# Loading a float32 image row by row into its padded plane and normalising it there

## The diff under test

The packed buffers X go. XN becomes two planes, one for each parity of the image number; the DMA writes the 56 floats of each image row to their place in the plane (rows 57 floats apart), and the normalisation reads and writes the same elements. An image comes as two halves of 28 rows, each as one DMA for each t. For image n+2 the upper half is requested in step 4 of image n, after all of image n has been normalised, and the lower half in step 0 of image n+1, after all products of image n. The border of the planes is set to zero in three small memsets instead of one of the whole plane. The pieces of the statistics are taken in the order in which they arrive. The 16 bit buffers of the last image lie in the free plane and in a new buffer MIX, and its chunk 3 shares the buffer of chunk 1.

```diff
+PIECE_ORDER = (0, 1, 4, 5, 2, 3, 6, 7)
+QROWS = H * KT // PIECES
...
-        X = sb("X", [P, 2, KT, PIX])
         X1 = sb("X1", [P, 2, KT, NB * WIDE])
-        XN = sb("XN", [P, KT, FLAT])
+        XN = sb("XN", [P, 2, KT, FLAT])
...
+        MIX = sb("MIX", [P, 2, 4, KT, WIDE + 2], F16)
...
+        def image_rows(parity, t, first, count):
+
+            return pixels_of_one(XN[:, parity, t, WP * (first + 1) + 1:WP * (first + count + 1) + 1])
...
-            def load_image(src, parity):
+            def load_half(src, parity, half, loaded):
+
+                rows = H // 2
                 for t in range(KT):
-                    sp.dma_start(X[:, parity, t, :], src[:, t, :]).then_inc(x_loaded[t], 16)
-
-            for i in range(2 * KT):
-                t, half = divmod(i, 2)
-                part = slice(half * PIX // 2, (half + 1) * PIX // 2)
-                sp.dma_start(X[:, 0, t, part], x_dram[0, :, t, part]).then_inc(first_loaded[i], 16)
+                    sp.dma_start(image_rows(parity, t, rows * half, rows),
+                                 src[:, t, rows * W * half:rows * W * (half + 1)].rearrange("p (r c) -> p r c", c=W)
+                                 ).then_inc(loaded[KT * t + half], 16)
+
+            for half in range(2):
+                load_half(x_dram[0], 0, half, first_loaded)
...
             sp.dma_start(WRAW, conv_w).then_inc(convw_loaded, 16)
-            load_image(x_dram[1], 1)
+            for half in range(2):
+                load_half(x_dram[1], 1, half, x_loaded)
...
+                    if j == 0 and im.after and later(im.n):
+
+                        src = image(x_dram, im.n + 1)
+                        sp.wait_ge(prod_done, im.n * NB * TAPS)
+                        load_half(src, 1 - im.parity, 1, x_loaded)
...
-                    if j == NB - 2 and im.after2:
+                    if j == NB - 3 and im.after2:
 
                         sp.wait_ge(xn_ready, (im.n + 1) * NB)
-                        load_image(image(x_dram, im.n + 2), im.parity)
+                        load_half(image(x_dram, im.n + 2), im.parity, 0, x_loaded)
...
-            def x_piece(n, parity, piece):
-
+            def x_piece(n, parity, at):
+
+                piece = PIECE_ORDER[at]
                 t, quarter = divmod(piece, PIECES // KT)
-                if quarter == 0:
-                    act.wait_ge(x_loaded[t], n * 16)
-                size = KT * PIX // PIECES
-                src = X[:, parity, t, quarter * size:(quarter + 1) * size].rearrange("p (a b) -> p a b", a=2)
-                piece_sums(0, src, piece, (n * PIECES + piece) * 2)
+                if quarter % 2 == 0:
+                    act.wait_ge(x_loaded[piece // 2], n * 16)
+                piece_sums(0, image_rows(parity, t, QROWS * quarter, QROWS), piece, (n * PIECES + at) * 2)
...
-                last_reader = (n - 1) * NB + min(b + 1, NB - 1) + 1
-                if later(last_reader):
-                    act.wait_ge(prod_done, last_reader * TAPS)
-                act.activation(pixels(XN[:, :, inner(b)]), rows4(X[:, parity, :, cols_of(b)]), ACT.Identity,
+                act.activation(pixels(XN[:, parity, :, inner(b)]), pixels(XN[:, parity, :, inner(b)]), ACT.Identity,
                                bias=NORM_UP[:, 0, parity, 1:2], scale=NORM_UP[:, 0, parity, 0:1]).then_inc(xn_ready, 1)
```

More of the change, by code:

```diff
@@ L141, in program @@
         STAT = slice(WIDE, WIDE + 2)
-        x_loaded = [sem(f"x_loaded{t}") for t in range(KT)]
+        x_loaded = [sem(f"x_loaded{i}") for i in range(2 * KT)]
         first_loaded = [sem(f"first_loaded{i}") for i in range(2 * KT)]
@@ L260, in pixels_of_one, with rows_of_one @@
             return ap.rearrange("p (r c) -> p r c", c=WP)[:, :, 0:W]
+        def rows_of_one(ap):
+            return ap.rearrange("p (r c) -> p r c", c=W)
         def rows4(ap):
@@ L300, in program @@
         JOINS = STEPS_PER_PART[-1]
[L302 to L306, removed]
+        free_plane = XN[:, 1 - END_PARITY, :, :].rearrange("p t s -> p (t s)").bitcast(F16)
+        per_chunk = 2 * NP * KT * (WIDE + 2)
+        MIXED = [free_plane[:, 0:per_chunk].rearrange("p (h i t s) -> p h i t s", h=2, i=NP, t=KT), MIX]
+        ROW_SUMS = free_plane[:, per_chunk:per_chunk + 2 * KT * WT * KT * P].rearrange("p (u t s) -> p u t s", u=2, t=KT)
         HALF, MINUS_HALF, MINUS = 0, 1, 2
@@ L312, in mixed @@
         def mixed(q, h, i):
-            return MIXED[q][:, h, i, :, 0:WP * CHUNKS[q][1]]
+            return MIXED[q % 2][:, h, i, :, 0:WP * CHUNKS[q][1]]
         def plane_rows(q, a):
@@ L318, in plane_rows @@
             begin = WP * (2 * first + a)
-            one = XN[:, :, begin:begin + WP]
+            one = XN[:, END_PARITY, :, begin:begin + WP]
             return bass.AP(one.tensor, one.offset, [list(one.ap[0]), list(one.ap[1]), [2 * WP, n], list(one.ap[2])])
@@ L387, in _ @@
         def _(pool):
-            pool.memset(XN[:, :, :], 0.0).then_inc(border_ready, 1)
+            planes = XN[:, :, :, :].rearrange("p b t s -> p (b t) s")
+            pool.memset(planes[:, :, WP:WP * (H + 1) + 1].rearrange("p b (r c) -> p b r c", c=1)[:, :, 0::WP, :], 0.0
+                        ).then_inc(border_ready, 1)
+            pool.memset(planes[:, :, 0:WP], 0.0).then_inc(border_ready, 1)
+            pool.memset(planes[:, :, WP * (H + 1) + 1:FLAT], 0.0).then_inc(border_ready, 1)
             pool.memset(HL[:, :, :, :].rearrange("p h t s -> p (h t s)").bitcast(F32), 0.0).then_inc(border_ready, 1)
@@ L439, in tail @@
             def tail():
[L440 to L444, removed]
+                pool.wait_ge(prod_done, END * NB * TAPS)
+                for q in range(2):
+                    pool.memset(MIXED[q][:, :, :, :, WIDE:WIDE + 2].rearrange("p h i t s -> p (h i t) s"), 0.0
+                                ).then_inc(border_ready, 1)
                 for q in range(len(CHUNKS)):
@@ L460, in piece_sums @@
                 for h, func in enumerate((ACT.Identity, ACT.Square)):
-                    junk = JUNK[kind][:, h, :].rearrange("p (a b) -> p a b", a=2)
-                    junk = rows4(junk) if kind else junk
+                    junk = rows4(JUNK[1][:, h, :].rearrange("p (a b) -> p a b", a=2)) if kind else rows_of_one(JUNK[0][:, h, :])
                     if later(before + h - 1):
@@ L481, in x_piece_sum @@
                     act.wait_ge(first_loaded[piece // 2], 16)
-                size = KT * PIX // PIECES
                 if piece >= 2:
                     act.wait_ge(sums_ready[0], 2 * (piece - 1))
-                act.activation(JUNK[0][:, piece % 2, :], X[:, 0, t, quarter * size:(quarter + 1) * size], ACT.Identity,
+                act.activation(rows_of_one(JUNK[0][:, piece % 2, :]), image_rows(0, t, QROWS * quarter, QROWS), ACT.Identity,
                                accum_out=PART[:, 0, 0, piece:piece + 1]).then_inc(sums_ready[0], 2)
@@ L569, in _ @@
             root(0, 0)
-            act.wait_ge(border_ready, 1)
+            act.wait_ge(border_ready, 3)
             normalise(0, 0, 0)
@@ L575, in _ @@
             act.wait_ge(consts_ready, SETUP)
-            act.wait_ge(border_ready, 2)
+            act.wait_ge(border_ready, 4)
             for i in range(WT - 1):
@@ L649, in flatten @@
                     act.wait_ge(prod_done, B * NB * TAPS)
-                act.activation(pixels(XN[:, :, inner(b)]), pixels(X1[:, END_PARITY, :, wide_of(b)]), ACT.Identity,
+                act.activation(pixels(XN[:, END_PARITY, :, inner(b)]), pixels(X1[:, END_PARITY, :, wide_of(b)]), ACT.Identity,
                                bias=NORM_UP[:, 1, END_PARITY, 1:2], scale=NORM_UP[:, 1, END_PARITY, 0:1]).then_inc(flat_ready, 1)
             def high_parts(q):
-                if q == 2:
-                    act.wait_ge(parts_done, NP * KT)
+                if q >= 2:
+                    act.wait_ge(parts_done, NP * KT * (q - 1))
                 if q == 0:
-                    act.wait_ge(border_ready, 5)
+                    act.wait_ge(border_ready, 6)
                 for idx, i in enumerate(PARTS):
@@ L725, in slots_free, with shifted @@
                     dve.wait_ge(added, (g - 1) * SUMS + TPT * row + len(taps))
-            def shifted(j, k, count=1, step=1):
-                one = XN[:, :, tap_of(j, k)]
+            def shifted(parity, j, k, count=1, step=1):
+                one = XN[:, parity, :, tap_of(j, k)]
                 return bass.AP(one.tensor, one.offset, [list(one.ap[0]), [step, count], list(one.ap[1]), list(one.ap[2])])
@@ L741, in products, with last_product @@
                 if row == 0:
-                    dve.tensor_tensor(PROD[:, 0:3, :, :], weights(0, 3), shifted(j, 0, 3), ALU.mult).then_inc(prod_done, 3)
+                    dve.tensor_tensor(PROD[:, 0:3, :, :], weights(0, 3), shifted(parity, j, 0, 3), ALU.mult).then_inc(prod_done, 3)
                 elif row == 1:
-                    dve.tensor_tensor(PROD[:, 3:6:2, :, :], weights(3, 2, 2), shifted(j, 3, 2, 2), ALU.mult
```

(30 more changed lines are left out.)

## The computation

```python
def _L0_conv_ref(x, w1, bn_gamma, bn_beta, bn_mean, bn_var, w2, b2):   # involution
    t = jnp.einsum('bchw,oc->bohw', x, w1)                 # 256 -> 64 channels
    ...                                                    # batch norm with given statistics, relu
    weight = jnp.einsum('bchw,oc->bohw', t, w2) + b2[None, :, None, None]
    weight = weight.reshape(B, GROUPS, 1, KK, H, W)        # 16 groups, 9 taps, per pixel
    xp = jnp.pad(x, ((0, 0), (0, 0), (1, 1), (1, 1)))
    patches = ...                                          # the 9 shifted copies of xp
    return (weight * patches).sum(axis=3).reshape(B, C, H, W)

def _L1_conv_ref(x, weights):                              # 3 x 3 convolution, 256 -> 256
    real_w = weights.reshape(C_OUT, C_IN, K, K)
    scale = jnp.mean(jnp.abs(real_w), axis=(1, 2, 3), keepdims=True)
    ...                                                    # the weights used are scale * sign(real_w)

# _gn: group norm with 32 groups over channels and pixels of one image
x = x + _L0_conv_ref(_gn(x), ...)
x = x + _L1_conv_ref(_gn(x), L1_conv_weights)
```

## Where the time went without the edit

| | before |
|---|---|
| median of 3 runs | 2034.89 us (2033.6 to 2035.11) |
| the profiled execution's own time | 2033.95 us |
| its span in the trace | 2032.1 us |
| PE busy | 1974.3 us (97%) |
| DVE busy | 1814.4 us (89%) |
| POOL busy | 1672.7 us (82%) |
| ACT busy | 1241.7 us (61%) |
| moved by DMA | 108.08 MB in 36162 packets |

### Profiler output for the unedited kernel

The page is one execution under the profiler, slowest core; times in us unless marked ns, Lnnn a source line. Parts: engine busy times, 40 slices in busy tenths (PEclk is TensorE's granted clock), DMA queues, the critical chain, the costliest instruction groups (busy, mean ns, idle before and its releaser), DMA issues.

```text
span 2032.1 us, 33186 instructions
## 1 busy us (share of the span) xinstructions
PE 1974.3 (97%) x10862; PEld 966.0 (48%) x10862; DVE 1814.4 (89%) x2101; ACT 1241.7 (61%) x2120; POOL 1672.7 (82%) x795
## 2 busy tenths in 40 slices
PE   7969999999999999999999999999999999999999
PEld 4434444444444444444444444444444444444455
DVE  6888999898999989999898999989899998999866
ACT  6867575665757567575665757566575765745431
POOL 3689888888888888888888888888888888888861
PEclk9979999999999999999999999999999999999999
DMA  4100202002020200202011020200202011000001
GB/s 182 64 1 19 91 29 91 19 29 93 28 92 28 91 30 28 91 28 92 30 36 80 28 88 28 91 28 28 93 28 91 28 65 54 28 28 28 28 37 55
DMA packets 36162, 108.08 MB, mean 53 GB/s; under 512 B 2960, under 2 KB 30704, under 8 KB 31984
## 3 DMA queue, kind: packets, MB, share of 16 engines
q1 hardware_dynamic: 35952, 105.55, 13.5%
HBM read 54.16 MB, written 51.38 MB: 52 GB/s over the span
## 4 chain that ended last, share of the span: by engine, by line
PE 79%; DVE 9%; issue 7%; ACT 3%; POOL 0%; DMA 0%; SPq 0%; DVEq 0%; ACTq 0%; POOLq 0%
PE PS L1023 60%; PE PS L989 5%; PE PS L1004 4%; PE PS L978 4%; PE PS L1162 3%; PE PS L1048 3%; ACT JUNK_X L465 2%; DVE WZ L777 1%; DVE PROD L742 1%; DVE PROD L744 1%; DVE HL L785 1%; DVE T L770 1%; ACT PS L534 1%; DVE PROD L746 1%; DVE X L792 1%
## 5 line engine op out<-in xcount | busy, mean ns | idle before, releaser
L1023 PE MATMUL PS<-HL,CW 128*128 128x456 f16 (+1 forms) x7560 | 1546.9, 354 | 2.1 <-DVE HL L785 2.0
L436 POOL TENSOR_TENSOR X<-X,PROD 128x912 f32<-128x912 f32 x630 | 1337.5, 2123 | 87.5 <-POOL X L436 44.8
L1023 PEld LDWEIGHTS PS<-HL,CW 128*128 128x128 f16 x7560 | 708.8, 97 | 722.3 <-issue 75.1
L523 ACT ACTIVATE WH<-PS,B,MASK 96x456 f16<-96x456 f32 x336 | 243.6, 725 | 311.5 <-PE PS L989 309.7
L465 ACT ACTIVATE JUNK_X<-X 128x784 f16<-128x784 f32 (+1 forms) x464 | 411.1, 888 | 17.4 <-POOL X L436 10.5
L742 DVE TENSOR_TENSOR PROD<-PS,XN 128x2736 f32<-128x2736 f32 x112 | 336.6, 3005 | 56.0 <-PE PS L1004 46.5
L436 POOL TENSOR_TENSOR X<-PROD 128x912 f32<-128x912 f32 x105 | 223.4, 2128 | 159.2 <-DVE PROD L742 159.2
L749 DVE TENSOR_TENSOR PROD<-PS,XN 128x1824 f32<-128x1824 f32 x112 | 230.1, 2054 | 65.0 <-PE PS L1004 53.0
L512 ACT ACTIVATE T<-PS,BNF 64x228 f16<-64x228 f32 x224 | 120.3, 537 | 251.1 <-PE PS L978 247.9
L777 DVE SCALAR_TENSOR_TENSOR WZ<-PS,B,WH 96x456 f16<-96x456 f32 x336 | 228.2, 679 | 21.7 <-ACT WH L523 21.3
L744 DVE TENSOR_TENSOR PROD<-PS,XN 128x1824 f32<-128x1824 f32 x112 | 229.4, 2048 | 1.9 <-POOL X L436 1.9
(11 more groups left out here) (81 smaller groups left out, 999.9 us busy)
## 6 DMA issues: line engine op xcount, KB each, us to landing
out_dram<-X SPq DMA_DIRECT2D x111, 448.0 KB, 2.9
X<-x_dram SPq DMA_DIRECT2D x30, 1568.0 KB, 9.9
X<-x_dram SPq DMA_DIRECT2D x4, 784.0 KB, 6.7
X<-conv_w_dram SPq DMA_DIRECT2D x1, 2304.0 KB, 11.9
out_dram<-X SPq DMA_DIRECT2D x2, 224.0 KB, 1.9
X<-w2t_dram SPq DMA_DIRECT2D x1, 144.0 KB, 7.2
SEL<-sel_dram SPq DMA_DIRECT2D x1, 72.0 KB, 6.7
GAVG<-group_avg_dram SPq DMA_DIRECT2D x1, 64.0 KB, 8.1
```

What stands on the lines that cost most here:

```text
L436: pool.tensor_tensor(acc, PROD[:, 0, :, :] if i == 1 else acc, PROD[:, k, :, :], ALU.add).then_inc(added, 2 if i == 1 else 1)
L523: act.activation(WH[:, buf, :], PS[0:TPT * WROWS, WTILE, 0:WIDE], ACT.Identity, bias=B2[:, 2, i:i + 1], scale=MASK[:, :]).then_inc(high_re ...
L1023: ins = pe.matmul(PS[:, CONV + o, rows], CW[:, t, k, P * o:P * (o + 1)], HL[:, h, t, tap_of(b, k)][:, rows], start=first, stop=last)
```

## On the chip

Run time went up by 0.56%.

The kernel after took 2046.74 us (median of 4 runs, 2045.64 to 2046.88), the kernel before 2035.0 us in the same comparison (2033.6 to 2036.55): a ratio of 1.0056, 95% interval 1.0039 to 1.0074, so 8 to 15 us more. The profiled execution took 2045.64 us, its span 2043.8 us, 11.7 us more than before.

The account below looks back on a forecast made before the run. TensorE was taken to bound the kernel from the third image on, DMA the start. 2034.9 us plus 21 us for image 0's slower load gave 2056 us, range 2043 to 2084 in 8 of 10 cases.

Parts of the forecast that it names:

- The path: Kernel start: the last constant, queued behind image 0, lands at 13.7 us; everything after it moves by about 21 us.
- The size of one row: DMA of image 0: about 34 ns per 224-byte row, so 30 us an image instead of 9.
- two bounds: One 224-byte row: 9 ns by bytes (image 8 us); at equal cost per packet, 122 ns (image 109 us).
- the sum: Whole kernel: 2034.9 us before plus 21 us shift at the start, giving 2056 us.
- Image 1's sums: Step 0 of image 0: image 1 lands about 40 us later; its first sums may add a few microseconds.
- The steady state: Later images: loads hidden, step about 16.5 us, half lands in about 17; of 0.95 us idle per 120, none returns.
- The other side: Start within 2 us; earlier upper half and lost wait return about 7 us over 14 images: 2029 us; faster 0.06.

## Review

### Why the prediction was right in direction and about twice too large

**The main cause** is the time that image 0 takes in rows of 224 bytes at the start, where nothing runs beside it. With image 0 alone put back into long runs the changed kernel fell from 2046.74 to 2036.51 us; with image 0 alone in rows the kernel before rose from 2034.71 to 2043.68 us. The small rest goes with where the lower half of a later image is requested: with image 0 in long runs and that request moved from an image's first step to its second, the kernel took 2034.70 us.

**The path** was right. The prediction said that the chain at the start stands on the last constant, which is queued behind image 0, and that everything after it moves along. The constant landed at 22.07 us instead of 13.74, and the first product started at 35.91 instead of 26.68. The wait has two parts that the profile shows. VectorE's last sum of image 0 ended at 20.37 us (12.92 before), 7.45 us later; and the sync engine was held at the first constant's issue until 15.98 us, issued eight more at 0.47 us each, and the last landed 1.69 us after VectorE was ready. Between the constant and the first product a further 0.9 us was lost. Of that, 0.41 us is one pair of matmuls that took 0.97 us instead of 0.56, with the granted clock at 0.50 (the lower level) instead of 0.96; with image 0 in long runs the pair took 0.96 us as well, so this part is not the rows of image 0.

**The size of one row was the step that failed.** The prediction took about 34 ns for one row on one DMA engine, a middle between two bounds, so 30 us for image 0 and 21 us of shift. The windows show 204 GB/s while the rows move, with all 16 engines busy: 204 / 16 = 12.8 GB/s each, so 224 bytes in 17.6 ns, and 3.21 MB in about 16 us. That is half the rate of the long runs (420 GB/s) instead of about a quarter. The shift up to the first product was 9.2 us, and the sum 2034.9 + 9.2 would have been 2044.1 us. The measured 2046.74 us lies in the range of 2043 to 2084, near its lower end. The other 2.5 us of the profiled loss came after the first product (0.16 + 0.71 + 1.64), where the sum had no term: it expected none from the steady state and left the few microseconds that it named for image 1 out.

The Trainium skill (DMA: Bandwidth & Descriptors, Specifications) puts the least transfer for line rate at 512 bytes; this trace agrees, with rows of 224 bytes at half the rate of runs of 6.3 KB. The same page (Why small descriptors are slow) gives a cost of 27% for 256 byte descriptors, by which rows would move at some 307 GB/s, an estimate from 420 x 0.73; the measured 204 GB/s is lower, and the measurement decides.

**Image 1's sums** were expected to hold up step 0 of image 0 by a few microseconds. They did not. Its rows were in by about 43 us, some 17 us later than image 1 in the kernel before (about 25.5 us) and not 40. Its four loads were issued by 37.85 us, ScalarE read image 1 from 39.98 us on, and among ScalarE's waits up to 175 us the only one put down to an image's load is 4.7 us at the start, for image 0.

**The steady state** was expected to hide the loads, and it does: TensorE is busy 119.04 of 120 us, against 119.05 before. A half comes in two loads, and each landed 9.3 us after its issue (the median), where 17 us were expected for the half. A block step takes 16.3 to 18.5 us and 17.3 on average, not 16.5, which changes nothing here. In-place normalisation costs nothing (1.12 us for a block, as before) and gives nothing back, as expected. What was missed is small: the request for the lower half falls on the loop's jump at every second image, and the first products lost 1.64 us over the later images in the profiled execution; with the request one step later it was 0.66 us.

**A remainder of 0.7 us in image 1** lies at TensorE's clock. Its granted clock is 0.50 there (the lower level, 1.2 GHz) until shortly after the convolution has begun. Counted from the first products of block 2, it rose after about 2.7 us in the kernel before, 4.1 us in the changed kernel and 4.4 us with image 0 packed. It rose after 2.8 to 3.1 us in the changed kernel with the request one step later, in the same with image 0 packed besides, and in the kernel before with image 0 alone in rows. So the late rise goes with the request in an image's first step, but no rows move at that time, and whether it is its consequence or scatter stays open.

**The other side**, rows that cost little more than their bytes, did not happen: it needed the start within 2 us of before, and the first product started 9.2 us later.

### What to carry to other kernels

- Here a load that writes short runs into a padded tile was nearly free where it hid behind compute, and its extra time showed where the kernel starts with it. Load the first image in long runs and give only the later ones the short rows: that was worth about 10 of 11.7 us.
- What was queued behind the load of many short rows waited for its transfer and was also issued late, as the sync engine was held until 15.98 us. Look at when the last small constant lands, not only at the large load.
- Where a request can go out in several steps of a loop, try it away from the loop's jump: with image 0 in long runs, one step later was worth 1.8 us, of which the profiles put 0.8 us in the images behind the jumps.

### What the runs showed that was not expected

- Rows of 224 bytes moved at 204 GB/s and runs of 6.3 KB at 420 GB/s, with the DMA engines busy throughout in both. One row took 17.6 ns of an engine, far below the 122 ns of a packet of 2.9 KB in the kernel before.
- The issue of a small DMA behind the rows held the sync engine for 3.85 us instead of 0.46.
- A loop pass started later with rows in flight, though no engine needs their data there: at one jump VectorE started 1.70 us after the matmuls it needs, 1.13 us with the rows moved away and 1.01 us in the kernel before. Why is open.
- TensorE's clock rose up to 1.7 us earlier or later in the same stretch from kernel to kernel, and in one execution it fell for 4 us in a stretch where the kernel before kept its full clock.
